# Loading each block of x in two halves of 64 partitions, from two issuing engines

### What is the reference?

```python
xn = _layernorm(x, axis=-1)
s = _L0_attn_ref(xn, in_proj_w, conv_w, conv_b, dt_bias, A_log, D, norm_w, out_proj_w)
g = _silu(_L0_ffn_ref(xn, gate_t, up_t, down_t, gate_s, up_s, down_s))
x = x + s * g
```

### What was edited?

The two loads of x by SyncE now carry only partitions 0 to 63 of each block. ScalarE issues the loads of partitions 64 to 127, ahead of `load_tables`. Each load adds 16 to the block's semaphore, so VectorE's statistics wait for 32.

```diff
-                sp.dma_start(x[:, 0, :], x_in[0:OWN, :]).then_inc(x_loaded[0], 16)
-                sp.dma_start(x[:, 1, :], x_in[OWN:T, :]).then_inc(x_loaded[1], 16)
+                for c in range(2):
+                    sp.dma_start(x[0:P // 2, c, :], x_in[c * OWN:c * OWN + P // 2, :]).then_inc(x_loaded[c], 16)
                 weights(0)
                 weights(2)
...
+                for c in range(2):
+                    act.dma_start(x[P // 2:P, c, :], x_in[c * OWN + P // 2:(c + 1) * OWN, :]).then_inc(x_loaded[c], 16)
                 load_tables()
                 high(0)
...
                 def statistics(c):
 
-                    dve.wait_ge(x_loaded[c], 16)
+                    dve.wait_ge(x_loaded[c], 32)
                     dve.bn_stats(stats[:, c, :], x[:, c, :]).then_inc(stat_done, 1)
```

### What did one profiled run look like?

How to read it: one execution, slowest core, us unless ns; L and a number is a source line. 1 busy time by engine, 2 the same in 40 slices (tenths; PEclk the granted TensorE clock), 3 DMA queues, 4 the chain that set the end, 5 groups by cost and what they waited for, 6 DMA issues and landing times.

```text
span 305.0 us, 7711 instructions; the slowest of 8 cores (303.2 to 305.0 us)
## 1 busy us (share of the span) xinstructions
PE 292.9 (96%) x2292; PEld 260.7 (85%) x2292; DVE 243.9 (80%) x545; ACT 248.2 (81%) x432; POOL 249.0 (82%) x138
## 2 busy tenths in 40 slices
PE   5799899999999999999999999999999999999994
PEld 5699789888988989898898989898898979888784
DVE  2697697989893888858886698868888797959996
ACT  2457959999999978999789997999689996998231
POOL 2556569697999949998599959999699959999591
PEclk9999999999999999999999999999999999999998
DMA  7999899979997999979998699979996599800000
GB/s 167 312 353 314 249 352 329 329 211 300 294 318 277 258 296 267 337 238 260 324 330 280 165 295 320 328 243 282 309 329 217 180 278 327 250 4 1 2 3 34
DMA packets 19624, 75.98 MB, mean 249 GB/s; under 512 B 2176, under 2 KB 3328, under 8 KB 18304
## 3 DMA queue, kind: packets, MB, share of 16 engines
q1 hardware_dynamic: 17712, 64.41, 68.1%
q0 software_dynamic: 1728, 11.01, 11.9%
q10 hardware_dynamic: 144, 0.07, 0.1%
HBM read 75.15 MB, written 0.33 MB: 247 GB/s over the span
## 4 chain that ended last, share of the span: by engine, by line
PE 77%; ACT 7%; DVE 6%; issue 5%; POOL 3%; DMA 1%; DVEq 0%; ACTq 0%; POOLq 0%
PE p_x L1147 25%; PE p_g L1167 11%; PE p_o L1181 11%; PE p_y L1265 5%; PE p_y L1256 4%; PE p_bc L1283 3%; PE p_bc L1127 3%; POOL w_lo L423 2%; ACT w_hi L536 2%; PE p_bc L1295 2%; PE p_t_prev L1222 2%; PE p_bc L1130 2%; PE p_t L1222 2%; PE p_t L1229 2%; DMA x_tok<-in_x 1%
## 5 line engine op out<-in xcount | busy, mean ns | idle before, releaser
L423 POOL TENSOR_TENSOR w_lo<-w_raw,w_hi 128x1024 fp32r<-128x1024 f32 (+1 forms) x95 | 224.0, 2387 | 11.6 <-DVE decay L795 6.4
L536 ACT ACTIVATE w_hi<-w_raw 128x1024 fp32r<-128x1024 f32 (+1 forms) x95 | 95.6, 1046 | 3.6 <-DMA w_raw<-in_dt_w 3.6
L780 DVE SCALAR_TENSOR_TENSOR x_conv<-p_x,param_cols,x_conv 128x255 f32<-128x255 f32 (+2 forms) x192 | 77.6, 473 | 1.2 <-ACT x_conv L548 1.0
L1147 PE MATMUL p_x<-xn_hi,w_hi 128*128 128x256 f32 x256 | 74.9, 292 | 0.9 <-DVE w_lo L768 0.5
L1147 PE MATMUL p_x<-xn_hi,w_lo 128*128 128x256 f32 x256 | 72.3, 283 | 0.0
L1147 PE MATMUL p_x<-xn_lo,w_hi 128*128 128x256 f32 x256 | 72.3, 282 | 0.0
L1147 PEld LDWEIGHTS p_x<-xn_hi,w_hi 128*128 128x128 f32 x256 | 48.8, 191 | 2.1 <-issue 1.1
L1147 PEld LDWEIGHTS p_x<-xn_lo,w_hi 128*128 128x128 f32 x256 | 49.0, 191 | 0.1
L1147 PEld LDWEIGHTS p_x<-xn_hi,w_lo 128*128 128x128 f32 x256 | 48.9, 191 | 0.0
L548 ACT ACTIVATE x_conv<-p_x,param_cols 128x256 f32<-128x256 f32 x64 | 32.5, 558 | 6.8 <-PE p_x L1147 6.2
L579 ACT ACTIVATE decay<-decay,dt_by_token 128x128 f32<-128x128 f32 x104 | 31.8, 390 | 0.0
(11 more groups left out here) (196 smaller groups left out, 603.1 us busy)
## 6 DMA issues: line engine op xcount, KB each, us to landing
w_raw<-in_w_items SPq DMA_DIRECT2D x104, 512.0 KB, 12.0
decay<-cum_rows_dram SPq DMA_DIRECT2D x7, 1024.0 KB, 7.4
ffn_w<-in_gate_t POOLq DMA_DIRECT2D x4, 896.0 KB, 10.5
ffn_w<-in_up_t POOLq DMA_DIRECT2D x4, 896.0 KB, 11.1
ffn_w<-in_down_t POOLq DMA_DIRECT2D x3, 1024.0 KB, 11.1
ffn_scale<-in_gate_s SPq DMA_DIRECT2D x4, 224.0 KB, 15.7
x_tok<-in_x SPq DMA_DIRECT2D x2, 256.0 KB, 3.7
ffn_w<-in_down_t POOLq DMA_DIRECT2D x1, 512.0 KB, 10.0
```

The costliest lines, as they stand in the source:

```text
L423: pool.tensor_tensor(lo_ring[n % NRING][:, cs], raw(n)[:, cs], hi_of(n)[:, cs].bitcast(F32), ALU.subtract).then_inc(lo_pool, 1)
L536: act.activation(hi_of(n)[:, cs], raw(n)[:, cs], ACT.Copy).then_inc(hi_act, 1)
L780: dve.scalar_tensor_tensor(dst[:, s:], src[:, 0:n - s], cw[:, col, TAPS - 1 - s:TAPS - s], dst[:, s:], ALU.mult, ALU.add).then_inc(taps, 1)
L1147: last = pe.matmul(bank[:, t * T:(t + 1) * T], w[:, ks], a[:, k, :], start=k == 0 and m == 0, stop=k == KH - 1 and m == 2)
```

### How long did it take before?

| what | value |
|---|---|
| time, median of 3 runs | 306.04 us (305.9 to 307.51) |
| the profiled execution's own time | 306.55 us |
| its span on the slowest core (core 5) | 305.0 us (all cores 303.2 to 305.0) |
| TensorE busy | 292.9 us, 96% |
| VectorE / ScalarE / GpSimd busy | 243.9 / 248.2 / 249.0 us |
| mean granted TensorE clock, by core | 0.996 to 1.0 |

### Faster or slower?

Change in run time: +0.91%.

| | before | after |
|---|---|---|
| median over runs | 306.41 us (305.9 to 307.51, 6 runs) | 309.29 us (309.19 to 309.61, 6 runs) |
| ratio | 1 | 1.0091, 95% interval 1.0069 to 1.0114 |
| span of the profiled run, slowest core | 305.0 us (core 5) | 308.1 us (core 2) |
| spans of all cores, mean | 304.1 us | 305.9 us |

The changed kernel is slower by 0.9%. All ratios leave out slow executions (the cores of one die at a lower clock and over 1% longer, or the time over 1.5% above the fastest of the same kernel), while the medians of the experiments are taken over all. Measured again on another chip, beside other kernels, it took 309.44 us and the kernel before 308.04 us: 1.0046 (1.0017 to 1.0076). So the direction holds, and its size is 0.5 to 0.9%.

What follows compares the result with a forecast made beforehand. The prediction took the wait for x's first block, then TensorE with 77% of the chain, as the bound; 306.0 us less 0.2 us for block 0's faster bytes gave 305.8 us, range 304.7 to 307.0 us.

Steps and rivals of the forecast that it cites:

- a shift of the start carries to the end nearly whole: Whole chain after the first products at 11.47 us: TensorE holds 77% of it, so an earlier start carries nearly whole.
- at most 0.6 us could be won on block 0, likely 0.2 us: Block 0's load at the start: two queues move its bytes in 0.75 instead of 1.4 us; 0.2 us taken.
- ScalarE and SyncE pay 0.38 us an issue, and SyncE less with fewer rows: Issues at the start: ScalarE's two at 0.38 us each, off the path; SyncE's fewer rows may bring weights a trace earlier.
- block 1 has slack and needs no term of its own: Second block of x: its statistics start at 6.20 us, right behind block 0's, so it has slack; no term given.
- The way to slower that the prediction named: ScalarE's halves, issued about 1.5 us, land at 6.2 instead of 4.9 us: 1.3 us more, 307.3 us; slower 0.10.
- the later table load costs nothing: ScalarE's start: table load begins about 1.9 instead of 1.70 us, ends near 3.2 us, before real work at 6.78 us.

### Why was the prediction wrong?

The prediction was 305.8 us, within 304.7 to 307.0 us, no change that matters; measured were 309.29 us, 0.9% slower, and 0.5% slower on a second chip.

**The main cause.** Block 1 of x, the core's own 128 tokens, lands late, and TensorE then runs its first work at a lower clock. The statistics of block 1 began at 5.64 us on the average core before and at 7.24 us after, seven of eight cores now waiting for the transfer. The one core on which it was in time had a span of 303.1 us, as before; the slowest, at 308.1 us, got block 1 at 7.67 us. From the slowest core of before to the slowest core after the 3.1 us of added span divide as follows: 1.47 us is block 1 (statistics at 6.20 and 7.67 us). Another 1.73 us comes up to the end of the first long run of products, `p_bc`: 0.47 us from the statistics to the first projection products, 0.71 us over these, and 0.55 us over the run of `p_bc` (2.87 and 3.42 us). Their sum is 3.2 us. From 11 to 17 us, where most of this second part lies, the granted clock was 0.50, where it had been 1.00. That the clock costs something of its own was seen by doubling the dummy products that TensorE runs at the start: with x as late as in the changed kernel the clock stayed at 1.00, the long products started 0.7 us earlier, and the median went from 309.44 to 308.89 us.

**A further step, read from the traces and not tested by itself.** With block 1 late, VectorE normalises it while GpSimd already makes the low part of the first weight. It then took 1.41 us or more instead of 0.55 us, on five cores of eight in the changed kernel (in a second profile of it on all eight), on three in the kernel before. These five had spans of 306.2 to 308.1 us, the other three of 303.1 to 304.5 us, and the granted clock of 0.50 was recorded only among the five. The slowest core of before was one of its three, so this step is not in the division above.

**That a shift of the start carries to the end nearly whole: right.** TensorE holds 78% of the chain that ended last, and over the eight cores 1 us of later start of `p_bc` went with about 1.2 us of span.

**That at most 0.6 us could be won on block 0, likely 0.2 us: the wrong size, and the wrong sign.** The first bytes did flow at a higher rate, 364 and 389 GB/s where before there were 102 to 343 GB/s, but they started 0.4 us later, and by 3.6 us no more had arrived (some 324 against 338 KB). They also belong to four halves at once. Block 0's statistics began at 4.66 us on average, against 4.45 us before. The Trainium skill ("DMA: Bandwidth & Descriptors", Rules for kernel authors) says of two transfers to disjoint partition halves "Don't bother — they serialize", since all use the same 16 DMA engines. The trace agrees that nothing is gained: block 0 got 0.2 us later.

**That ScalarE and SyncE pay 0.38 us an issue, and SyncE less with fewer rows: wrong.** An issue of half a block took 0.56 to 0.60 us on SyncE and 0.58 to 0.87 us on ScalarE; of a whole block 0.37 to 0.42 us on either, both at once included. With the four halves all issued by SyncE the last one was issued at 2.94 us, 1.4 us after the whole block had been, and the kernel was 0.4% slower without a second queue.

**That block 1 has slack and needs no term of its own: the step that failed.** The forecast took the slack of the slowest core of before, where block 1 had landed at about 5.1 us and was wanted at 6.20 us. On six of the eight cores the slack was 0.5 us or less, on one none (landed at 5.6 us, wanted at 5.68 us). And it did not ask what longer issues and a second queue do to the second transfers. With whole blocks on two queues both blocks landed 5.0 to 5.8 us after their issue on four of eight cores, instead of 2.9 to 4.1 us, and the kernel was 0.3% slower. With both changes together the last half landed 4.0 to 6.5 us after its issue. Most of the delay goes away with the weights that SyncE issues behind x: with no weight issued before x was in, block 1's statistics began at 6.18 instead of 7.35 us. The way to slower that the prediction named, both of ScalarE's halves landing at 6.2 us, is of this kind. But it put the delay on block 0 and at 1.3 us, and gave slower one chance in ten; the late half was the second one, and it was ScalarE's on two cores only and SyncE's on six.

**That the later table load costs nothing: right.** It started at 2.6 instead of 1.7 us (forecast about 1.9 us), and with it held back in the kernel before, block 1's statistics still began at 5.59 us on average (308.66 against 308.37 us, a ratio of 1.0015 with 1 inside its interval).

**Not settled:** why an issue of 64 partitions takes longer than one of 128, why only one queue's second half is late on each core, how the weights behind it delay it while only 41 to 72 GB/s flow (4.0 to 6.0 us, slowest core), and why even without weights behind them block 1 is 0.5 us late. Nor was the second queue run with the weights issued no earlier than before.

### What carries over to other kernels?

In this kernel the transfer that everything waits for was best left whole, first on one queue, with the less urgent traffic behind it on the same queue: there it landed 2.9 to 4.1 us after its issue, and on two queues up to 5.8 us (whole blocks) or 6.5 us (halves). Before giving a second transfer no term because it has slack, read the slack on every core, not on one. Judge a split by the landing of the last piece that is needed, not of the first, and on every core, since the slowest one sets the time. And where TensorE waits at the start, a delay can be paid more than once: as the wait, as the lower clock after it, and as a collision of instructions that had been apart.

### What did the runs show of the hardware?

- An issue of a transfer of 64 partitions (128 KB) took 0.56 to 0.60 us on SyncE, one of 128 partitions (256 KB) 0.37 to 0.42 us. Smaller was dearer.
- Two queues that start together with whole blocks each issue as fast as one alone (0.37 and 0.41 us), but the landing then varies by core between 3.3 and 5.8 us in one run.
- The Trainium skill ("SBUF — State Buffer", Can I just issue two DMAs to hit both halves?) puts two transfers at once, to tiles at partitions 0 and 64, at only 6% more rate than one. Here there was no gain at all by landing: 4.66 us against 4.45 us to the first statistics.
- VectorE's normalisation (128x512) took 0.55 us, and 1.41 us or more when GpSimd's low part of a weight (1.26 us) had started before it or began 0.10 us after it.
- The first projection products after the late block took 1.19 or 1.20 us instead of 0.71 us on five cores of eight in one profile and on two of eight in another of the same kernel, so this part of the loss comes and goes. On the core shown it lasted about 6 us after an idle wait of 2.28 us.
